# Graph attention with residual norm, 16 x 1024 x 512: q and k from seven products of halves, and one turning per step

## The edit

In `project`, q and k of a batch come from a Strassen-Winograd scheme: weights and x are cut into 2 x 2 blocks, sums of blocks are made on VectorE, and seven block products (M1 to M7, each four tiles of six matmuls) take the place of eight. VectorE adds up the products in `u2` and `u3`; ScalarE copies M1. The low parts of x are made on GpSimd. x blocks sit in a ring of five places, x is loaded into one buffer, and the loops over batches are written out. All weights are split before wv is loaded.

In `attend`, both tiles of a step lie side by side, and one instruction turns them after the masking of the next step; the inverse sums ride along as 32 more columns of the next unit's first turning. At the end the last multiply-add of the norm goes from GpSimd to VectorE.

```diff
+    A11, A12, S4, A22, S1, S2, S3 = range(7)
+    B11, B21, T2, T3, T1, T4, B22, B12 = X_ITEMS = range(8)
+    X_RING = 5
+    STEPS = 9
+    TILES = 4
     QK_RING, V_RING = 4, 2
+    STEP_M1, STEP_M2, STEP_M6, STEP_V0, STEP_M7, STEP_M5, STEP_M4, STEP_M3, STEP_V1 = range(STEPS)
+    PRODUCT = {STEP_M1: (A11, B11), STEP_M6: (S2, T2), STEP_M2: (A12, B21), STEP_M7: (S3, T3), STEP_M5: (S1, T1),
+               STEP_M4: (A22, T4), STEP_M3: (S4, B22)}
+    V_HALF = {STEP_V0: (0, (B11, B21)), STEP_V1: (1, (B12, B22))}
+    LAST_USE = {B11: STEP_V0, T2: STEP_M6, B21: STEP_V0, T3: STEP_M7, T1: STEP_M5, T4: STEP_M4, B22: STEP_V1, B12: STEP_V1}
+    NEWEST = {STEP_M1: B11, STEP_M6: T2, STEP_M2: B21, STEP_V0: B21, STEP_M7: T3, STEP_M5: T1, STEP_M4: T4, STEP_M3: B22,
+              STEP_V1: B12}
+    ACT_STEPS = (STEP_M1,)
+    DVE_STEPS = (STEP_M2, STEP_M6, STEP_V0, STEP_M7, STEP_M5, STEP_M4, STEP_M3, STEP_V1)
+    W_SUMS, X_SUMS = (S1, S2, S4, S3), (T2, T3, T1, T4)
...
+        def x_free(engine, b, item):
+            old = b * len(X_ITEMS) + item - X_RING
+            if old >= 0:
+                engine.wait_ge(filled, filled_at(old // len(X_ITEMS), LAST_USE[old % len(X_ITEMS)], TILES - 1))
...
+            def load_x(b, n):
+                if b:
+                    sp.wait_ge(x_lo_done, b * len(X_ITEMS))
...
+            sp.wait_ge(w_lo_done, 2 * len(W_ORDER))
+            sp.dma_start(w_raw[0][:, :, :], wv.rearrange("(k p) n -> p k n", p=P)).then_inc(w_in[2], 16)
+            for b in range(BATCH):
+                store_qk(b, STEP_M2)
+                store_v(b, STEP_V0)
+                if b + 1 < BATCH:
+                    load_x(b + 1, 0)
+                    load_x(b + 1, 1)
...
+            def low_x(b, item):
+                at = place(b, item)
+                pool.wait_ge(x_hi_done, b * len(X_ITEMS) + item + 1)
+                whole = x_block(*X_BLOCK[item]) if item in X_BLOCK else x_sum(item)
+                nc.gpsimd.tensor_tensor(x_lo[:, at, :, :], whole, x_hi[:, at, :, :].bitcast(F32), ALU.subtract
+                                        ).then_inc(x_lo_done, 1)
...
+            for b in range(BATCH):
+                for step in range(STEPS):
+                    pe.wait_ge(x_lo_done, b * len(X_ITEMS) + NEWEST[step] + 1)
+                    to = bank[(b * STEPS + step) % 2 * TILES:]
+                    for j in range(TILES):
+                        before = b * STEPS + step - 2
+                        emptied(pe, before // STEPS, before % STEPS, j)
+                        if step in PRODUCT:
+                            c, item = PRODUCT[step]
+                            which, m = j // 2, j % 2
+                            if b == 0 and j % 2 == 0:
+                                pe.wait_ge(w_lo_done, 2 * W_ORDER.index(c) + which + 1)
+                            terms = [(i, l, k) for i, l in TERMS for k in range(2)]
+                            for n, (i, l, k) in enumerate(terms):
+                                last = nc.tensor.matmul(to[j][:, :], w[i][:, c, which, k, m * P:(m + 1) * P],
+                                                        x[l][:, place(b, item), k, :],
+                                                        start=n == 0,
+                                                        stop=n == len(terms) - 1)
...
+            for b in range(BATCH):
+                for j in range(TILES):
+                    copy_m1(b, j)
+                high_x(b, T3)
+                if b == 0:
+                    act.wait_ge(w_in[2], 16)
+                    nc.scalar.activation(wv_hi[:, :, :], w_raw[0][:, :, :], ACT.Copy).then_inc(wv_hi_done, 1)
+                for item in (T1, T4, B22, B12):
+                    high_x(b, item)
+                if b + 1 < BATCH:
+                    for item in (B11, B21, T2):
+                        high_x(b + 1, item)
...
+            def sum_x(b, item):
+                to = x_sum(item)
+                before = b * len(X_SUMS) + X_SUMS.index(item) - 2
+                if before >= 0:
+                    dve.wait_ge(x_lo_done, before // len(X_SUMS) * len(X_ITEMS) + X_SUMS[before % len(X_SUMS)] + 1)
+                for n in range(2):
+                    dve.wait_ge(x_in[n], (b + 1) * 16)
+                first = {T1: ((0, 1), (0, 0)), T2: ((1, 1), (0, 1)), T3: ((1, 1), (0, 1)), T4: ((1, 1), (0, 1))}[item]
+                nc.vector.tensor_tensor(to, x_block(*first[0]), x_block(*first[1]), ALU.subtract).then_inc(x_summed, 1)
+                done = summed_at(b, item) - SUMS[item] + 1
+                if item in (T2, T4):
+                    dve.wait_ge(x_summed, done)
+                    nc.vector.tensor_tensor(to, to, x_block(0, 0), ALU.add).then_inc(x_summed, 1)
+                if item == T4:
+                    dve.wait_ge(x_summed, done + 1)
+                    nc.vector.tensor_tensor(to, to, x_block(1, 0), ALU.subtract).then_inc(x_summed, 1)
...
+                if step == STEP_M6:
+                    emptied(dve, b, STEP_M2, j)
+                    nc.vector.tensor_tensor(u2[:, j, :], u2[:, j, :], got, ALU.add).then_inc(dve_emptied, 1)
+                elif step == STEP_M2:
+                    emptied(dve, b, STEP_M1, j)
+                    if b:
+                        dve.wait_ge(qk_out[j], 16 * stores_before(b, step))
+                    nc.vector.scalar_tensor_tensor(out=out, in0=got, scalar=bias_qk[:, which, m:m + 1], in1=u2[:, j, :],
+                                                   op0=ALU.add, op1=ALU.add).then_inc(dve_emptied, 1)
...
+                for step in DVE_STEPS:
+                    for j in range(TILES):
+                        empty(b, step, j)
+                    if step == STEP_V0:
+                        sum_x(b, T4)
+                    if step == STEP_M5 and b + 1 < BATCH:
+                        sum_x(b + 1, T2)
...
-        prob_first = sb("prob_first", [P, RING, N], F32)
-        prob_second = sb("prob_second", [P, RING, N], F32)
+        prob_all = sb("prob_all", [P, RING, 2 * N + BLK], F32)
...
-            def turn(b, t, e):
-                until(dve, exped, b, TILES, 2 * t + e + 1)
+            def turn(b, t):
                 u = t // T
-                if t % T == 0 and e == 0:
+                blocks = 2 * FJ
+                if t % T == 0:
                     until(dve, part_mixed, b, UNITS * CHUNKS, (u - 1) * CHUNKS)
-                nc.vector.transpose(prob_t[:, u % 2, :, e, t % T, :],
-                                    prob(t, e).rearrange("p (j c) -> p j c", j=FJ)
+                    if not (b is FIRST and u == 0):
+                        until(dve, inverted, b, UNITS, u)
+                        until(dve, inv_out, b, UNITS * KB * 16, (u - 2) * KB * 16)
+                        blocks += 1
+                until(dve, exped, b, TILES, 2 * t + 2)
+                nc.vector.transpose(prob_t[:, u % 2, 0:blocks, t % T, :],
+                                    prob_all[:, t % RING, 0:blocks * BLK].rearrange("p (j c) -> p j c", j=blocks)
                                     ).then_inc(turned, 1)
 
-            def turn_inv(b, u):
-                until(dve, inverted, b, UNITS, u + 1)
-                until(dve, inv_out, b, UNITS * KB * 16, u * KB * 16)
-                nc.vector.transpose(inv_t[:, :], row_inv[:, :]).then_inc(inv_turned, 1)
...
-                    turn(b, t, 1)
-                if there(b, t + 1, STEPS):
-                    turn(b, t + 1, 0)
-                u = t // T - 1
-                if t % T == 0 and there(b, u, UNITS):
-                    turn_inv(b, u)
+                    turn(b, t)
...
+            def end_finish(o):
+                zo = end_z[:, o % ENDS, :]
+                dve.wait_ge(end_std, o + 1)
+                nc.vector.tensor_scalar(zo, zo, end_mean_var[:, o % ENDS, 0:1], end_inv_std[:, o % ENDS:o % ENDS + 1],
+                                        ALU.subtract, ALU.mult).then_inc(end_finished, 1)
```

More of the change, by code:

```diff
@@ L92, in project, with filled_at @@
         block = ctx.enter_context(nc.Block())
[L94 to L113, removed]
+        def filled_at(b, step, j):
+            return (b * STEPS + step) * TILES + j + 1
@@ new lines, in act_count, with dve_count, emptied @@
+        def act_count(b, step, j):
+            return (b * len(ACT_STEPS) + ACT_STEPS.index(step)) * TILES + j + 1
+        def dve_count(b, step, j):
+            return (b * len(DVE_STEPS) + DVE_STEPS.index(step)) * TILES + j + 1
+        def emptied(engine, b, step, j):
+            if b < 0:
+                return
+            if step in ACT_STEPS:
+                engine.wait_ge(act_emptied, act_count(b, step, j))
+            else:
+                engine.wait_ge(dve_emptied, dve_count(b, step, j))
@@ new lines, in summed_at, with w_block, w_sum @@
+        def summed_at(b, item):
+            return b * sum(SUMS.values()) + sum(n for i, n in SUMS.items() if i <= item)
+        def w_block(which, out, k):
```

(238 more changed lines are left out.)

122 lines of the change are left out of this document (65 added, 57 removed).

## The computation

```python
q = (x @ Wq + bq).reshape(b, n, 8, 64)
k = (x @ Wk + bk).reshape(b, n, 8, 64)
v = (x @ Wv + bv).reshape(b, n, 8, 64)
logits = einsum('bqhd,bkhd->bhqk', q, k) / sqrt(64)
logits = where((adj > 0)[:, None], logits, -1e9)
out = einsum('bhqk,bkhd->bqhd', softmax(logits), v).reshape(b, n, 512)
return layernorm(x + relu(out @ Wo + bo))
```

## Baseline

| what | value |
|---|---|
| time, median of 3 runs | 3513.09 us (3511.36 to 3514.05) |
| the profiled execution: its time, its span | 3509.16 us, 3507.4 us |
| busy share of the span: PE, DVE, ACT, POOL | 94%, 78%, 59%, 50% |
| 1240 to 3460 us (attention), 2,220 us: PE, DVE, ACT, POOL busy | 2082.81, 2214.39, 1878.21, 1643.67 us |
| 100 to 1200 us (mostly projections): PE, DVE, ACT, POOL busy | 1076.57, 412.03, 117.98, 70.82 us |
| the chain that ended last, by engine | DVE 54%, issue 12% |
| one 128x1024 float32 op of two tensors: DVE (L995), POOL (L648) | 1.23 us, 2.36 us |
| one out_v emptying of 128x512 on DVE (L316) | 0.69 us |
| four matmuls of L229, first at 17.20 us; at 22.36 us | 2.04 us; 1.09 us |

### Profiler output for the unedited kernel

The page is one execution under the profiler, slowest core; times in us unless marked ns, Lnnn a source line. Parts: engine busy times, 40 slices in busy tenths (PEclk is TensorE's granted clock), DMA queues, the critical chain, the costliest instruction groups (busy, mean ns, idle before and its releaser), DMA issues.

```text
span 3507.4 us, 108218 instructions
## 1 busy us (share of the span) xinstructions
PE 3310.2 (94%) x45280; PEld 2461.7 (70%) x45280; DVE 2720.6 (78%) x3653; ACT 2052.3 (59%) x3460; POOL 1758.3 (50%) x1401
## 2 busy tenths in 40 slices
PE   8999999999997989999999999999999999999997
PEld 6888888888885666666666666666666666666665
DVE  3333333333334999999999999999999999999996
ACT  1000000000002778888888888888888888888884
POOL 0200000000001457768777687776877778777665
PEclk9999999999998999999999999999999999999999
DMA  5644444444443555656556665565656656566553
GB/s 156 189 120 117 135 125 119 119 140 119 117 136 98 154 149 170 180 172 180 173 170 180 172 181 171 170 182 172 178 173 170 181 173 176 173 168 184 163 143 113
DMA packets 385360, 548.85 MB, mean 156 GB/s; under 512 B 194176, under 2 KB 194176, under 8 KB 384896
## 3 DMA queue, kind: packets, MB, share of 16 engines
q1 hardware_dynamic: 384896, 542.35, 53.7%
HBM read 407.38 MB, written 134.74 MB: 155 GB/s over the span
## 4 chain that ended last, share of the span: by engine, by line
DVE 54%; issue 12%; PE 2%; POOL 1%; ACT 0%; DMA 0%; DVEq 0%; POOLq 0%; ACTq 0%
DVE prob_t L960 23%; DVE prob_first L950 16%; DVE prob_second L950 14%; PE score L744 1%; DVE neg_max L950 1%; DVE inv_t L968 0%; PE mixed L760 0%; PE mixed L776 0%; POOL prob_second L729 0%; ACT prob_first L840 0%; DMA att<-in_L_gnn_Wo_dram 0%; PE score L815 0%; POOL inv_std L727 0%; POOL neg_mean L724 0%; POOL qk_part L685 0%
## 5 line engine op out<-in xcount | busy, mean ns | idle before, releaser
L744 PE MATMUL score<-qk_part 64*128 64x512 f32 x6144 | 857.0, 410 | 161.3 <-DVE neg_max L950 156.5
L760 PE MATMUL mixed<-prob_t,v_block 32*64 32x256 f32 x32768 | 982.4, 379 | 3.1 <-issue 2.4
L760 PEld LDWEIGHTS mixed<-prob_t,v_block 32*64 32x64 f32 x32768 | 711.2, 131 | 239.0 <-issue 134.3
L744 PEld LDWEIGHTS score<-qk_part 64*128 64x128 f32 x6144 | 561.8, 186 | 448.4 <-DVE neg_max L950 287.6
L840 ACT ACTIVATE prob_first<-prob_first,neg_max 128x1024 f32<-128x1024 f32 x512 | 585.6, 1144 | 279.4 <-DVE neg_max L950 277.7
L960 DVE STREAM_TRANSPOSE prob_t<-prob_second 128x1024 f32<-128x1024 f32 x512 | 650.3, 1270 | 0.0
L950 DVE CUSTOM_DVE_ANT_0 prob_second<-score,mask 128x1024 f32<-128x1024 f32 x512 | 639.7, 1249 | 0.0
L960 DVE STREAM_TRANSPOSE prob_t<-prob_first 128x1024 f32<-128x1024 f32 x512 | 631.3, 1233 | 4.4 <-ACT prob_first L840 4.3
L950 DVE CUSTOM_DVE_ANT_0 prob_first<-score,mask 128x1024 f32<-128x1024 f32 x512 | 621.9, 1215 | 9.1 <-PE score L744 9.1
L840 ACT ACTIVATE prob_second<-prob_second,neg_max 128x1024 f32<-128x1024 f32 x512 | 586.3, 1145 | 1.6
L258 ACT ACTIVATE xt_hi<-x_raw 128x2048 fp32r<-128x2048 f32 x32 | 61.3, 1916 | 887.9 <-DMA x_raw<-in_x_t_dram 887.9
(11 more groups left out here) (79 smaller groups left out, 4028.8 us busy)
## 6 DMA issues: line engine op xcount, KB each, us to landing
v_block<-v_all SPq DMA_DIRECT2D x1024, 96.0 KB, 2.4
qk_all<-out_qk SPq DMA_DIRECT2D x256, 256.0 KB, 2.4
adj_in<-in_adj_dram SPq DMA_DIRECT2D x128, 512.0 KB, 5.2
qk_part<-qk_all SPq DMA_DIRECT2D x256, 256.0 KB, 4.0
x_raw<-in_x_t_dram SPq DMA_DIRECT2D x32, 1024.0 KB, 7.4
v_all<-out_v SPq DMA_DIRECT2D x512, 64.0 KB, 1.7
qk_part<-qk_all SPq DMA_DIRECT2D x256, 128.0 KB, 3.1
v_block<-v_all SPq DMA_DIRECT2D x512, 64.0 KB, 2.8
```

Source lines behind the costliest of these rows:

```text
L744: last = nc.tensor.matmul(score[e][:, cols], q_part[rows, u % 2, a, s * P:(s + 1) * P], k_part[rows, u % 2, c, cols], start=n == 0, stop=n ...
L760: last = nc.tensor.matmul(mixed[cols, i, 0:QT * BLK], v_block[rows, 2 * j + odd, :], prob_t[rows, u % 2, 2 * j + odd, :, :, :] .rearrange( ...
```

## On the chip

The edit cost 2.6% of the run time.

The changed kernel takes 3603.86 us (3602.43 to 3606.53) against 3513.45 us before: a ratio of 1.026, 95% interval 1.0244 to 1.0275. It is 90 us slower. The profiled execution has a span of 3601.3 us, 93.9 us above the span before.

What follows compares the result with a forecast made beforehand. It took TensorE to set the pace in the projections and VectorE never idle in attention: 3513 - 13 (projections) - 34 (attention) - 3 (end) = 3463 us, 3410 to 3505 in 8 of 10 cases.

Steps and rivals of the forecast that it cites:

- a fixed 0.07 us per step and once per head: Attention, VectorE turnings: merging them saves this fixed time, 0.35 us a unit, 45 us in 128, of which 34 us kept.
- The prediction's 34 and 3 us: Attention and end: 34 us kept from fewer turnings, about 3 us from VectorE normalizing at the end.
- 90 us for seven block products: Projections, TensorE: 264 matmuls instead of 288 at the same rate save 5.6 us a batch, 90 us over sixteen.
- 54 us: Projections: TensorE waits for M4's banks from T+22.4 to T+26, losing some 3.6 us a batch, 54 us in fifteen.
- 13 us for the start: Start of the projections: fourteen weight splits on VectorE and wv loaded last make it an estimated 13 us later.
- 10 us for the clock: Projections: TensorE's clock may fall in the pauses, as its first products ran at half rate; 10 us taken.
- 13 us were to remain: Projections: of the 90 us gained, about 13 us remain after the losses.
- The pause before the second v step: Projections: VectorE empties M4 at T+26, TensorE wants the banks at T+22.4; some 3.6 us lost a batch.
- T2's two sums: Projections, VectorE: they wait for the next x, whose halves take 9.2 us to load, ahead of emptying M4.
- VectorE's normalizing: End of the kernel: normalizing on VectorE saves about 3 us.
- The way to slower that the prediction named: Wait for x before M4 costs 8 us a batch, halving the clock; TensorE eats attention's gain: about 3530 us; slower 0.10.

## Review

### Why the prediction was wrong

The prediction was 3463 us, faster by 50 us; the kernel takes 3603.86 us instead of 3513.45 us. Two terms had the wrong sign or size. Of the 141 us between forecast and measurement, the first makes about 120 us: the stretch behind the projections was to gain 37 us and lost 83 us.

**Attention: the step that failed.** In each step of attention VectorE masks two score tiles and turns two. The prediction said that one turning instead of two takes away a fixed 0.07 us per step and once per head, of which 34 us would remain. It asked what an instruction costs, not which earlier instruction the next one waits for. Before, the last two instructions ahead of a masking were turnings whose input it does not overwrite. With one turning per step and two places in the ring of tiles, the masking overwrites what the instruction directly ahead of it has just read, and must wait for that to be finished. A masking had started 0.08 us ahead of the listed end of the turning in front; now it started 0.14 us behind it. The step grew from 4.55 to 4.75 us, 102 us in 512 steps; less the 128 turnings of inverse sums (0.10 us each) and 4.5 us at the end that is about 85 us, and the time behind the projections grew from 2412.5 to 2495.3 us, by 83 us.

This is shown from both sides. With two turnings in the same place and layout, so that each masking waits for one two instructions back, the changed kernel took 3507.92 us instead of 3603.86 us. With a third place for the tiles and the long turning kept (and the low part of the output weights left out to make room), it took 3483.96 us. And the kernel before, given only that wait, rose from 3511.62 to 3629.13 us, by 0.23 us a step. So the wait is the main cause of the slower kernel: it cost 120 us (3603.86 less 3483.96), and the turning's own gain was swallowed.

The mechanism that the prediction counted on exists. With the third place the long turning holds VectorE 2.23 us where the two before held it about 2.29 us, and the time behind the projections is 3486.5 - 1107.9 = 2378.6 us, 34 us under that of before. The prediction's 34 and 3 us, 37 us in all, were nearly right for a kernel that does not have the wait.

The Trainium skill's page VectorE: DVE Perf Modes, section The DRAIN you can't avoid, says of a row of VectorE copies that a semaphore between them costs nothing extra, since the pipeline empties after each anyway; the same section adds that an instruction that is not held starts earlier. The traces here show the second: without the wait the masking started 0.08 us before the listed end of the turning, with it 0.14 us behind. Between these two instructions the wait was not free, 117.5 us where nothing else was changed, and the measurement decides.

**Projections: right in kind, too small in size.** The prediction gave 90 us for seven block products (M1 to M7) in the place of eight, 264 matmuls a batch instead of 288. It took back 54 us because VectorE makes the sums T2 of the next x, and waits for that x, before it empties the banks of the product M4, which TensorE needs for its second v step; 13 us for the start and 10 us for the clock; 13 us were to remain. The 5.6 us a batch came as said. The pause before the second v step was put at 3.6 us; in the batch read here it was 4.58 us, and 4.6 us on the mean of fifteen. Behind it the granted clock was 0.50, and the first product took 4.86 us instead of 2.80 us, 2.06 us more; over the fifteen batches it took 4.39 to 4.97 us, 1.8 us more on the mean or 27 us in all, where 10 us had been set aside. So a batch with a successor takes 68.2 us (1022.9 us from the first M7 to the last, over fifteen), 6.6 us above 61.6 us and 1 us above the 67.2 us of before. Fifteen of these lose 15 us, the last batch gains 5.6 us, and of the 11 us that the projections are slower about 2 us are left for the start, not 13. When the sums that stood in front of M4 were moved behind M3, the changed kernel fell to 3533.78 us, by 70 us, all of it in the projections; so the pause, and not the seven products, is what took their gain.

The longer pause has an owner. T2's two sums were counted at 1.23 us each. In the batch read here the first took 3.27 us where the same sum takes 1.22 us elsewhere: it started at 616.19 us, while GpSimd's second subtraction ran until 618.37 us, and ended 1.1 us after that. In ten more of the fifteen batches the first sum was held in this way (2.22 to 3.43 us); in the other four it started just ahead of that subtraction and took about 1.4 us, and the second sum took 3.25 us in its place. In the run with the sums moved, when GpSimd stood idle, both took 1.22 us. The Trainium skill's page SBUF — State Buffer, section SBUF: two separate sides, says that a VectorE instruction with two inputs from SBUF and a GpSimd instruction that reads SBUF exclude each other for the whole of an instruction. The trace agrees, with 3.27 us against 1.22 us.

**The end.** VectorE's normalizing was put at 3 us; from VectorE's first instruction in the loop of the last norm (3481.2 us before, 3579.6 us after) to the end of the span it is 26.2 us before and 21.7 us after, 4.5 us. In the 83 us that is contained.

**The range.** The way to slower that the prediction named, 8 us a batch in front of M4, came nearly true at 6.6 us. Its time of about 3530 us does not add up from its own terms: 15 x 8 us lost against 90 us gained, 13 us for the start and 3 us at the end give about 3553 us. The loss that decided was not among its rivals, because the waits of an engine on itself were not looked through.

### What to carry to other kernels

When two instructions of an engine are merged, look up for its neighbours how many instructions back the one lies that they wait for: one more turning of 1,024 columns in between was worth 0.23 us a step here, more than three times the 0.06 to 0.07 us that merging saves. A merged instruction wants one more buffer, or another instruction between it and whoever overwrites its input; one of 1.1 us was long enough here, one of 0.17 us was not. And a load or a sum for the next batch must not stand in an engine's order ahead of work that frees the bottleneck's banks.

### What the runs showed of the hardware that was not expected

- VectorE lost more by waiting for its own last instruction than the listed gap. The masking starts 0.14 us after the turning's listed end, but with a third place, without the wait, it starts 0.08 us before it (2.23 us against a listed 2.31 us): the cost is 0.22 us. It is the end of the turning waited for that counts: with the wait alone added to the kernel before, the masking starts 0.14 us behind that end whether or not another turning of 0.17 us lies between. The view of waits hardly shows it. This is VectorE's whole answer after, from 1200 to 3500 us (who waited for whom: us in total, times, longest):

```profile
DVE prob_all L1088 <- DVE prob_t L1105: 2.6, 15, 0.2
DVE prob_all L1088 <- PE score L881: 0.8, 2, 0.5
```

  By 0.23 us a step, in some 480 steps, over 100 us were lost there. Only the distance from start to start, laid beside that of another kernel, tells it.

- A VectorE sum of two SBUF tensors was held for 2 us by a GpSimd subtraction that had started first (3.27 us against 1.22 us); one of T2's two sums was held so, by 1.0 to 2.2 us, in each of the fifteen batches.
- A pause of 4.58 us on TensorE was followed by a granted clock of 0.50 and cost another 2.06 us; with T2's sums moved, a pause of 1.19 us was followed by a granted clock of 1.00 and a first product of 2.87 us (577.85 to 580.72), nearly the usual 2.80 us.
